# Eight-core cross-attention and mixture-of-experts kernel: new order of first loads, projection jobs and low parts

## The edit

The order of loads: context chunk 0 and wk ahead of x, wv ahead of wq. The first keys are projected first, then v job 0, the turn of x, one tile of v job 1, and q, which is now two jobs of one half each with a bank and an eviction of their own. The banks are named in a table instead of a ring. Some hi and lo parts change engine: wv_lo and wk_lo on VectorE, wq_lo and the lo part of chunk 2 on GpSimd, the hi parts of chunks 1 and 3 on ScalarE. Of the two late v jobs, one is now ahead of the turn of maxima, and v job 2 is ahead of the first units. The filler matmuls are 60 and 8 in place of 78 and 12.

```diff
 
 
 
-        JOBS = [("x",), ("k", 0, 0), ("k", 1, 0), ("q",), ("k", 0, 1), ("v", 0), ("v", 1), ("k", 0, 2), ("k", 0, 3),
-                ("k", 1, 1), ("k", 1, 2), ("k", 1, 3), ("v", 2), ("v", 3), ("v", 4), ("v", 6), ("v", 5)]
+        JOB_BANK = {("k", 0, 0): 4, ("k", 1, 0): 5, ("v", 0): 6, ("x",): 2, ("q", 0): 7, ("q", 1): 1, ("v", 1): 3,
+                    ("k", 0, 1): 4, ("v", 2): 5, ("k", 0, 2): 6, ("k", 0, 3): 7, ("k", 1, 1): 4, ("k", 1, 2): 5,
+                    ("k", 1, 3): 6, ("v", 3): 7, ("v", 4): 4, ("v", 5): 5, ("v", 6): 7}
+        JOBS = list(JOB_BANK)
         NJ = len(JOBS)
-        LATE_V = {0: ("v", 6), 1: ("v", 5)}
-        RING = 4
+        LATE_V = {0: ("v", 6)}
         job_at = {job: i for i, job in enumerate(JOBS)}
+
+        def same_bank_before(job):
+            users = [other for other in JOBS[:job_at[job]] if JOB_BANK[other] == JOB_BANK[job]]
+            return users[-1] if users else None
 
         LOWS = [job for job in JOBS if job[0] != "v"]
         low_at = {job: i for i, job in enumerate(LOWS)}
@@ -204,9 +209,7 @@
             eng.wait_ge(S_(f"q_in{m}"), 16 * NB)
 
         def ring_bank(job):
-            if job in LATE_V.values():
-                return pv_acc
-            return bank[4 + job_at[job] % RING]
+            return bank[JOB_BANK[job]]
 
 
 
@@ -312,7 +315,7 @@
         NH = E * FT
         LAG = 3
 
-        WARM_START, WARM_KEYS, WARM_COPY, WARM_TURN, WARM_NORM, WARM_SPLIT = 78, 12, 2, 8, 32, 4
+        WARM_START, WARM_KEYS, WARM_COPY, WARM_TURN, WARM_NORM, WARM_SPLIT = 60, 8, 2, 8, 32, 4
         ROUTE_AT = 5
         GATE_STEPS = 22
         ROOT_STEP = 11
@@ -375,14 +378,14 @@
                     eng.dma_start(w2_raw[e % 2][:, :, :].rearrange("p f d -> p (f d)"), W2[e, :, :])\
                        .then_inc(S_(f"w2_in{e % 2}"), 16)
 
-                eng.dma_start(x_sb[:, :, :].rearrange("p i d -> p (i d)"), x).then_inc(S_("x_in"), 16)
-                eng.dma_start(ident[:, :], ident_in).then_inc(S_("ident_in"), 16)
                 load_chunk(0)
                 load_w("k", wk)
+                eng.dma_start(x_sb[:, :, :].rearrange("p i d -> p (i d)"), x).then_inc(S_("x_in"), 16)
+                load_w("v", wv)
+                eng.dma_start(cols_c[:, :], cols).then_inc(S_("cols_in"), 16)
+                eng.dma_start(ident[:, :], ident_in).then_inc(S_("ident_in"), 16)
                 load_w("q", wq)
-                eng.dma_start(cols_c[:, :], cols).then_inc(S_("cols_in"), 16)
                 load_chunk(1)
-                load_w("v", wv)
                 load_chunk(2)
                 load_chunk(3)
                 eng.dma_start(rows_b[:, :], rows.broadcast_to([128, NROWS])).then_inc(S_("late_in"), 16)
@@ -407,13 +410,14 @@
                 eng.wait_ge(S_("rows_set"), 2)
                 first_k_hi(0)
                 first_k_lo(0)
-                wait_low(eng, ("q",))
+                wait_low(eng, ("q", 0))
                 stack_q(eng, 0)
                 for c in range(1, NCH):
                     first_k_hi(c)
                     first_k_lo(c)
                 for g in range(1, GP):
                     stack_k(eng, g, 0, NCH, f"k_in{g}")
+                wait_low(eng, ("q", 1))
                 stack_q(eng, 1)
                 wait_low(eng, ("k", 1, NCH - 1))
                 for g in range(GP, NG):
@@ -464,7 +468,8 @@
                                       ALU.subtract).then_inc(S_(f"w{n}_split"), 1)
 
                 inverse_deviation(0)
-                weight_lo("v")
+                weight_lo("q")
+                ctx_lo(eng, 2)
                 ctx_lo(eng, 3)
                 set_rows(1)
                 eng.wait_ge(S_("ident_in"), 16)
@@ -506,6 +511,8 @@
 
                 def ctx_hi(c):
                     eng.wait_ge(S_(f"ctx_in{c}"), 16)
+                    if c == NCH - 1:
+                        eng.wait_ge(S_("pad_made"), 1)
                     eng.activation(cT_hi[:, :, chunk(c)], raw_chunk(c), ACT.Copy).then_inc(S_(f"c_hi{c}"), 1)
 
                 def evacuate(job):
                 ctx_hi(0)
                 weight_hi("k")
-                evacuate(("x",))
-                weight_hi("q")
+                weight_hi("v")
                 eng.wait_ge(S_("cols_in"), 16)
                 evacuate(("k", 0, 0))
-                weight_hi("v")
                 evacuate(("k", 1, 0))
-                evacuate(("q",))
+                weight_hi("q")
+                evacuate(("v", 0))
+                evacuate(("x",))
+                ctx_hi(1)
+                evacuate(("q", 0))
+                evacuate(("q", 1))
                 ctx_hi(2)
+                evacuate(("v", 1))
                 evacuate(("k", 0, 1))
-                evacuate(("v", 0))
-                evacuate(("v", 1))
+                ctx_hi(3)
+                evacuate(("v", 2))
                 evacuate(("k", 0, 2))
                 evacuate(("k", 0, 3))
                 for c in range(1, NCH):
@@ -555,7 +567,7 @@
                 eng.wait_ge(S_("late_in"), 48)
                 eng.activation(tg[:, :], rows_b[:, GX:GX + 2], ACT.Tanh).then_inc(S_("tanh_made"), 1)
                 eng.activation(wr_hi[:, :, :], wr_raw[:, :, :], ACT.Copy).then_inc(S_("wr_hi"), 1)
-                for n in range(2, 5):
+                for n in range(3, 6):
                     evacuate(("v", n))
 
                 def expert_hi(e, q):
@@ -659,31 +672,24 @@
 
                 eng.memset(warm_bf[:, :], 0.0).then_inc(S_("warm_set"), 1)
 
-                def ctx_hi(c):
-                    eng.wait_ge(S_(f"ctx_in{c}"), 16)
-                    if c == NCH - 1:
-                        eng.wait_ge(S_("pad_made"), 1)
-                    eng.tensor_copy(cT_hi[:, :, chunk(c)], raw_chunk(c)).then_inc(S_(f"c_hi{c}"), 1)
-
+                def weight_lo(n):
+                    eng.wait_ge(S_(f"w{n}_hi"), 1)
+                    eng.tensor_tensor(w_lo[n][:, :, :], w_raw[n][:, :, :], w_hi[n][:, :, :].bitcast(fp32),
+                                      ALU.subtract).then_inc(S_(f"w{n}_split"), 1)
+
+                ctx_lo(eng, 0)
+                weight_lo("k")
                 eng.wait_ge(S_("x_in"), 16)
                 row_stats(0)
+                weight_lo("v")
                 normalise(0)
-                ctx_lo(eng, 0)
-                eng.wait_ge(S_("wk_hi"), 1)
-                eng.tensor_tensor(w_lo["k"][:, :, :], w_raw["k"][:, :, :], w_hi["k"][:, :, :].bitcast(fp32),
-                                  ALU.subtract).then_inc(S_("wk_split"), 1)
-                low_part(("x",))
-                eng.wait_ge(S_("wq_hi"), 1)
-                eng.tensor_tensor(w_lo["q"][:, :, :], w_raw["q"][:, :, :], w_hi["q"][:, :, :].bitcast(fp32),
-                                  ALU.subtract).then_inc(S_("wq_split"), 1)
-                ctx_hi(1)
-                ctx_lo(eng, 1)
                 low_part(("k", 0, 0))
                 low_part(("k", 1, 0))
-                low_part(("q",))
-                ctx_lo(eng, 2)
+                low_part(("x",))
+                ctx_lo(eng, 1)
+                low_part(("q", 0))
+                low_part(("q", 1))
                 low_part(("k", 0, 1))
-                ctx_hi(3)
 
                 def prepare_routes():
                     eng.wait_ge(S_("tanh_made"), 1)
@@ -996,15 +1002,13 @@
                             n += 1
                     return op
 
-                def project(job):
-                    at = job_at[job]
+                def project(job, tiles=None):
                     dst = ring_bank(job)
-                    if job in LATE_V.values():
-                        eng.wait_ge(S_("proj_read"), at)
-                    elif at >= RING:
-                        eng.wait_ge(S_("proj_read"), at - RING + 1)
-                        if at >= RING and JOBS[at - RING] in low_at:
-                            wait_low(eng, JOBS[at - RING])
+                    other = same_bank_before(job)
+                    if other:
+                        eng.wait_ge(S_("proj_read"), job_at[other] + 1)
+                        if other in low_at:
+                            wait_low(eng, other)
                     if job[0] == "k":
                         _, m, c = job
                         eng.wait_ge(S_("wk_split"), 1)
@@ -1022,21 +1026,24 @@
                     elif job[0] == "q":
                         eng.wait_ge(S_("wq_split"), 1)
                         wait_low(eng, ("x",))
-                        for m in range(KT):
-                            last = three(dst[:, S * m:S * m + S],
-                                         lambda a, k: (w_hi, w_lo)[a]["q"][:, k, 128 * m:128 * m + 128],
-                                         lambda a, k: (xT_hi, xT_lo)[a][:, k, :], clear=(m == 0))
+                        m = job[1]
+                        last = three(dst[:, 0:S],
+                                     lambda a, k: (w_hi, w_lo)[a]["q"][:, k, 128 * m:128 * m + 128],
```

(46 more changed lines are left out.)

## The computation

```python
def attention(q, k, v, wq, bq, wk, bk, wv, bv, wo, bo):
    qh = split_heads(q @ wq + bq)
    kh = split_heads(k @ wk + bk)
    vh = split_heads(v @ wv + bv)
    scores = einsum('bhsk,bhtk->bhst', qh, kh) / sqrt(16)
    attn = softmax(scores, axis=-1)
    return merge_heads(einsum('bhst,bhtk->bhsk', attn, vh)) @ wo + bo

def ffn(x, Wr, br, W1, b1, W2, b2):            # E=8, F=1024
    gates = entmax_1_5(x @ Wr + br)
    h = relu(einsum('td,edf->etf', x, W1) + b1[:, None, :])
    y = einsum('etf,efd->etd', h, W2) + b2[:, None, :]
    return einsum('etd,te->td', y, gates)

x = x + tanh(g_xattn) * attention(layernorm(x), ctx, ctx, ...)
out = x + tanh(g_ffn) * ffn(layernorm(x), ...)
```

## The kernel as it stood

| what | before |
|---|---|
| median of 3 runs | 213.76 us (213.61 to 229.56) |
| the profiled execution | 215.23 us, its slowest core's span 213.4 us |
| spans of the cores | 211.2 to 213.4 us; granted clock 0.992 on core 1, 0.997 on core 3, 1.000 on the others |
| TensorE busy | 205.6 us (96%) |
| VectorE, ScalarE, GpSimd busy | 166.3 us (78%), 148.8 us (70%), 35.6 us (17%) |
| one maximum (VectorE, 64 of them) | 990 ns |
| one lo part of 128x512 (VectorE) | 0.68 us |
| wv_lo of 128x512 (GpSimd) | 1.29 us |
| x, ident, a chunk, a weight | 256, 64, about 400, 256 KB |

### Profiler output for the unedited kernel

How to read it: one execution, slowest core, us unless ns; L and a number is a source line. 1 busy time by engine, 2 the same in 40 slices (tenths; PEclk the granted TensorE clock), 3 DMA queues, 4 the chain that set the end, 5 groups by cost and what they waited for, 6 DMA issues and landing times.

```text
span 213.4 us, 4879 instructions; the slowest of 8 cores (211.2 to 213.4 us)
## 1 busy us (share of the span) xinstructions
PE 205.6 (96%) x1888; PEld 164.7 (77%) x1888; DVE 166.3 (78%) x329; ACT 148.8 (70%) x310; POOL 35.6 (17%) x55
## 2 busy tenths in 40 slices
PE   8699998999999999999999999999999999999994
PEld 8598876645554455544469999999999999999994
DVE  2475979799899998984946688888698797878552
ACT  2446343778899899898821888886888888888440
POOL 8023990000000532505001001300000000000000
PEclk9969999999999999999999999999999999999999
DMA  5883175749920004101400045545255555000001
GB/s 86 254 279 106 65 310 210 311 147 307 302 94 3 0 3 155 43 3 25 175 0 3 0 155 187 200 175 170 106 197 200 200 200 197 0 3 0 0 3 49
DMA packets 7079, 26.27 MB, mean 123 GB/s; under 512 B 1384, under 2 KB 3312, under 8 KB 5008
## 3 DMA queue, kind: packets, MB, share of 16 engines
q1 hardware_dynamic: 7056, 25.96, 35.7%
HBM read 19.98 MB, written 0.26 MB: 95 GB/s over the span
## 4 chain that ended last, share of the span: by engine, by line
PE 84%; ACT 5%; DMA 4%; DVE 3%; SPq 1%; issue 1%; DVEq 0%
PE psum L1249 21%; PE psum L1267 21%; PE psum L1180 13%; PE psum L1056 7%; PE psum L1167 7%; PE psum L994 6%; ACT prob L583 3%; DMA wk_raw<-in_wk 3%; PE psum L987 2%; PE psum L1124 2%; DVE mx L702 1%; PE psum L1071 1%; ACT o_sb L573 1%; DMA q_st<-qp_hi 1%; PE psum L1086 1%
## 5 line engine op out<-in xcount | busy, mean ns | idle before, releaser
L702 DVE TENSOR_REDUCE mx<-psum 128x2 f32<-128x800 f32 (+2 forms) x64 | 61.5, 990 | 7.3 <-PE psum L1056 6.8
L583 ACT ACTIVATE prob<-psum 128x512 f32<-128x512 f32 (+1 forms) x112 | 57.3, 571 | 10.1 <-PE psum L1167 7.7
L822 DVE TENSOR_TENSOR w_lo<-w_raw,w_hi 128x512 fp32r<-128x512 f32 x56 | 38.5, 687 | 12.0 <-ACT w_hi L567 11.8
L567 ACT ACTIVATE w_hi<-w_raw 128x512 fp32r<-128x512 f32 x64 | 40.4, 631 | 0.0
L1267 PE MATMUL psum<-w_hi,h_hi 128*128 128x256 f32 x128 | 36.1, 282 | 0.0
L1267 PE MATMUL psum<-w_lo,h_hi 128*128 128x256 f32 x128 | 35.9, 281 | 0.0
L1267 PE MATMUL psum<-w_hi,h_lo 128*128 128x256 f32 x128 | 35.9, 281 | 0.0
L1180 PE MATMUL psum<-prob,v_sb 128*17 128x256 f32 (+1 forms) x416 | 35.1, 385 | 0.5
L1249 PE MATMUL psum<-xT_hi,w_hi 128*128 128x256 f32 x128 | 33.3, 282 | 0.0
L616 ACT ACTIVATE r_sb<-psum,cols_c 128x256 f32<-128x256 f32 x64 | 30.2, 472 | 4.4 <-PE psum L1249 3.1
L1249 PE MATMUL psum<-xT_hi,w_lo 128*128 128x256 f32 x128 | 33.0, 280 | 0.0
(11 more groups left out here) (157 smaller groups left out, 272.0 us busy)
## 6 DMA issues: line engine op xcount, KB each, us to landing
w_raw<-in_W SPq DMA_DIRECT2D x16, 1024.0 KB, 5.7
k_st<-kp_hi SPq DMA_DIRECT2D x14, 200.2 KB, 2.2
k_st<-kp_lo SPq DMA_DIRECT2D x7, 200.2 KB, 2.3
ctx_raw<-in_ctxT SPq DMA_DIRECT2D x2, 400.0 KB, 9.1
q_st<-qp_hi SPq DMA_DIRECT2D x4, 128.0 KB, 2.1
ctx_raw<-in_ctxT SPq DMA_DIRECT2D x1, 402.0 KB, 6.6
ctx_raw<-in_ctxT SPq DMA_DIRECT2D x1, 399.0 KB, 9.3
k_st<-kp_hi SPq DMA_DIRECT2D x6, 50.0 KB, 1.9
```

The lines of the kernel that those rows point to most:

```text
L567: eng.activation(dst, raw, ACT.Copy).then_inc(S_("we_hi"), 1)
L583: eng.activation(prob[gs % PR][0:r, 0:len(tiles), h, :], score_bank(gs, h)[0:r, 0:S * len(tiles)] .rearrange("p (n s) -> p n s", s=S), ACT ...
L702: eng.tensor_reduce(mx2[:, g % 2, st, :, c], slot_of(item).rearrange("p (h t) -> p h t", h=HG)[:, :, 0:real_width(c)], AX.X, ALU.max).then ...
L822: eng.tensor_tensor(dst, raw, hi.bitcast(fp32), ALU.subtract).then_inc(S_("we_lo"), 1)
```

## A guess before measuring

Where the change acts, TensorE was taken to set the end, with VectorE pacing the stretch to the first turn. Gains of 1.4 + 1.4 + 0.1, about 2.9 us, gave 210.9 us, range 209.0 to 212.8.

## Measured

Run time stayed within half a per cent, up by 0.4%.

The changed kernel takes 214.53 us (median of 7 runs, 214.25 to 214.88). Three of the seven runs of the kernel before beside it lay near 230 us, and such runs are left out of every comparison here; its other four have a median of 213.69 us (213.43 to 213.89). The ratio is 1.004, with a 95% interval of 1.0029 to 1.005. The change is slower by 0.8 us where 2.9 us less was forecast.

A forecast was written before the change was run, and what follows sets the result against it.

The forecast's parts named there:

- 1.4 us from the first loads: Front up to the first turn of maxima: earlier keys and halved q move the turn's units from 33.43 to about 32.0 us.
- 1.4 us from a v job taken out of attention: The job of 1.42 us fits into gaps ahead of the turn and is saved later, where TensorE is full.
- The keys' start: First key matmuls: start near 6.8 us, 2.75 us earlier, with 658 KB of loads ahead instead of 978 KB.
- The start of q: q projection: starts near 12.1 us, as before (12.03), with wq behind wv and its low part on GpSimd.
- From q to the first unit: Halving q drops one half's eviction and low part, about 0.9 us; first unit of maxima from 19.07 to about 17.6.
- The wait for the transfer: Ahead of the first unit: some 1.2 us of the head start becomes a wait for the transfer of q.
- The stretch that VectorE was said to pace: First unit to first turn: ten maxima of 0.99 us and five low parts on VectorE keep it at 14.4 us.
- The third term: The 0.61 us wait for a late v job's eviction stays in part, worth 0.1 us.
- The way to the other side: Fewer warm-up matmuls and gaps around q hold some core's clock at 1.2 GHz: 3 to 4 us more, about 214.5 us.

## Afterwards

### Why the prediction was wrong

The forecast was 210.9 us (209.0 to 212.8), by two terms: 1.4 us from the first loads and 1.4 us from a v job taken out of attention. A third was 0.1 us. The measured time is 214.5 us, a ratio of 1.004 (1.0029 to 1.005) to the kernel before. Neither of the two large terms came.

**The main cause.** Both gains ended ahead of the points that count. The keys start 2.9 us earlier (9.60 to 6.66 us, median of the cores), but q starts 1.36 us later, and the first unit of maxima (the first product of stacked q and k, whose maxima VectorE takes) starts at 18.93 us instead of 18.89. And from the first unit to the second turn of maxima, the window in which the v job was moved, the time is 23.84 us as against 23.74. The half behind the first turn lost 1.4 us, as forecast. The half ahead of it grew by 1.5, since the new order puts one more k job ahead of the last pair of units that the first turn needs. With only the jobs between the units put in another order, the window took 22.69 us. What remains is 0.16 us at the second turn in the median and 0.5 us on the slowest undisturbed core.

**The keys' start.** Forecast at 6.8 us, from 658 KB ahead instead of 978; measured 6.66. Right.

**The start of q.** This is the step that failed first. It was put at 12.1 us, as before, and was 13.3 us. The forecast looked at wq alone, and wq_lo was indeed done at 12.0 us on core 0. But two other things lie ahead of q. One is TensorE's own order: filler, v job 0, the turn of x, a tile of v job 1 and filler again keep it busy without a gap from the keys at 6.83 us to 12.84 on core 0, which is 6.0 us where the forecast left 5.3. The other is x, which now lands behind chunk 0 and wk and whose turn stands behind v job 0 on TensorE and on ScalarE: turn at 11.07 us on core 0, rounded at 11.77 behind the eviction of v, low part from 12.39 to 13.09, q at 13.23. That is the last 0.39 us. With x loaded ahead of wk again, its turn ahead of v job 0 and the second filler left out, TensorE had no gap, q stood 5.33 us behind the keys on every core, and the keys started 1.20 us later and q 0.13 us earlier than in the changed kernel. So that much of the head start was worth nothing. With the loads and keys put first on the kernel before and the other jobs as they were, q came 0.73 us later than before and the kernel was slower by a ratio of 1.012, in part by a fallen clock on four cores.

**From q to the first unit.** Forecast 5.5 us (12.1 to 17.6), by halving q; measured 5.6 us, as against 6.9 before. Right in size, though the 0.9 us that the forecast named for the halving do not add up to it; it was 1.3. The wait for the transfer was put at some 1.2 us and was 0.70 to 0.75 us on seven cores and 1.43 on the eighth. So the missed 1.2 us at q came through in full: the shorter way gave back what q had lost. The last of three transfers of q was issued 2.33 to 2.45 us ahead of the first unit on all 40 cores looked at. The Trainium skill, "DMA: Bandwidth & Descriptors", section "Anatomy of one DMA — SWDGE (gpsimd) path", gives about 2.0 us of fixed cost per transfer plus bytes at 436 GB/s; that section is about GpSimd's path, and the estimate from it for 128 KB is 2.3 us. Here, on SyncE's queue, the trace comes near it: 2.1 us to landing for the transfers of q's rounded part.

**The stretch that VectorE was said to pace.** The forecast held it at 14.4 us (first unit to the turn's own units, 19.00 to 33.43 on core 0) and let the v job into its gaps. It became 15.9 us (18.86 to 34.79). This is the second step that failed. VectorE paces only its end: the first turn follows the last pair of units by 3.14 or 3.15 us on every core, before and after. Ahead of that pair TensorE has no gap at all, so every job placed there costs its full time; before the change it was busy for 10.48 of 10.48 us on core 0, after it for 11.98 of 11.98, with one k job more. The v job itself did fit into the gap behind the pair: with it put back into attention and all else as changed, first unit to first turn stayed 15.12 us, and it came down to 13.35 to 13.89 only when the other jobs were spread as well, with one v job fewer ahead of the pair. It is saved later as forecast (the stretch between the turns fell from 10.1 to 8.7 us). With this job alone moved in the kernel before, to directly ahead of the turn, the window took 22.97 us instead of 23.74 (ratio 0.997, 0.9941 to 0.9999); its gaps of 0.53 and 0.40 us on core 0 are filled, and the job costs 0.92 us ahead of the turn and saves 1.69 behind it.

**Why not even that 0.8 us.** The change also puts single units between single jobs, and the v job ahead of the last unit instead of behind it. With only this order altered, so that the v job stands directly ahead of the turn and one v job fewer ahead of the pair, first unit to second turn took 22.7 us instead of 23.8 and the ratio fell from 1.004 to 0.9983 (0.9966 to 1.0001). That is where the rest went: 0.52 us of waiting for VectorE and 0.33 us of busy time for the same 86 matmuls on core 0, then 0.27 us behind the first turn.

**The third term.** The eviction of the late v job (0.61 us in the chain) was to be worth 0.1 us. In its place the chain now has a piece of ScalarE's probabilities of 0.61 us, at 37.32 us on core 0, and no run shows the 0.1 us by itself.

**The way to the other side.** The forecast's rival was a clock held at its 1.2 GHz level by fewer fillers. It did not happen: the mean clock of the cores is 0.998 to 1.000. The slower outcome needed no clock, only the two cancellations; that the rival was priced at about 214.5 us, the time measured, is chance.

**What stays open.** The slowest core's 0.5 us and the median's 0.16 rest on one profiled run of each kernel, and first units differ by up to 1 us among cores of one run. How much of the 0.8 us is the spread of the loads' landing was not tried.

### What to carry to other kernels

A head start on the first job is worth only what arrives at the first join, here the first product of q and k: trace the slower of the two operands from its load to that point, through every engine's order, and add up what stands ahead of it on TensorE, before pricing the faster one. In a stretch with gaps, find the instruction behind which the gaps begin (here the last pair of units): a job ahead of it costs its full time, and one behind it only what the gaps do not hold. And a job that fills a wait should stand directly ahead of the instruction that waits.

### What the runs showed of the hardware

- The clock fell behind a gap in the middle of the kernel, where no filler stands. With v job 5 taken from the slot ahead of the last unit, TensorE was busy for 0.45 us of the two from 32 to 34 us, and the granted clock then stood at 0.50 until 41 us on core 0; the kernel took 218.1 us in place of 214.5 (ratio 1.0216). With the same job late but another in its slot, six cores were busy for 0.56 to 0.65 us of these two, of which five fell to 0.50 and one did not; the other two were busy for 1.04 and 1.19 us and stayed at 1.00. The Trainium skill, "TensorE: Matmul & The Clock Gate", section "What's actually happening", says that a monitor sets the gate by how busy the array has lately been, to half or full rate only; the traces agree, with 0.50 and 1.00 as the levels.
- A unit next to another costs less than one alone: on core 0 two units in a row take 0.56 us of the chain and one by itself, between jobs, 0.38.
- The chain of waits named ScalarE's eviction of a v job as what released the first unit, 0.05 to 0.11 us behind it, on most cores. The code has no such wait; the constant 2.3 to 2.4 us from the last issue of q's transfer shows the true one.
